# Cross-layer tower on eight cores: the first two blocks in one phase of 20 units, layer 1's weights loaded by SyncE

### Which function is being tuned?

```
e = stack([tbl_f[ids[:, f]] for f in 39 fields], axis=1)      # (1024, 39, 16)
x0 = xk = e
for W in [f0, f1, f2]:                                        # each W: (g * 39, 128)
    b, f, d = x0.shape
    g = xk.shape[1]
    z = einsum('bfd,bgd->bfgd', x0, xk).reshape(b, f * g, d)
    cur = einsum('bpd,pm->bmd', z, W)
    outs.append(cur)
    xk = cur
z = sum(concatenate(outs, axis=1), axis=-1)                   # (1024, 384)
h = relu(concatenate([z, dense_ctx], axis=1) @ W_top1 + b_top1)
h = relu(h @ W_top2 + b_top2)
y = h @ W_top3
```

### What does the change do?

Blocks 0 and 1 now run as one phase of 20 units. It begins with six units of block 0 and then mixes the two (START); block 1's columns, rotation, z and layer 0 move to other places between them, and so do the next blocks' in phases 1 and 2. Block 1's columns and base have PSUM of their own (a bank of u_ps). SyncE loads layer 1's weights in eight pieces behind the indices; ScalarE loads w0 without waiting for the indices. VectorE adds w0's two halves before the third spread and does w1_low(0) after z; GpSimd does w1_low of pieces 2 to 7, after gathers 10, 11 and 12. Thirteen gathers instead of 15 stand ahead of the units, and the rest are spread anew. TensorE has six warm-up products instead of ten at the start and two after each placing of columns.

The diff, cut to its core ("..." marks what is left out):

```diff
@@ -56,8 +56,8 @@
...
-GATHERS_BEFORE = 15
-GATHERS_IN = [4, 3, 5, 5, 5, 5, 0, 0, 0, 0]
+GATHERS_BEFORE = 13
+GATHERS_IN = [0, 4, 7, 6, 6, 6, 0, 0, 0, 0]
 assert GATHERS_BEFORE + sum(GATHERS_IN) == sum(GATHERS) and len(GATHERS_IN) == NB
...
@@ -70,17 +70,23 @@
...
 GROUPS = -(-F // FU)
-UNITS = [(b, c, g) for b in range(NB) for g in range(GROUPS) for c in BLOCKS[b]]
-UNIT0 = [sum(GROUPS * len(x) for x in BLOCKS[:b]) for b in range(NB)]
+START = [(0, g) for g in range(6)] + [(1, 0), (1, 1), (1, 2), (0, 6), (1, 3), (0, 7), (1, 4), (1, 5), (0, 8),
+                                     (1, 6), (0, 9), (1, 7), (1, 8), (1, 9)]
+UNITS = [(c, c, g) for c, g in START]
+UNITS += [(b, c, g) for b in range(ONCHIP, NB) for g in range(GROUPS) for c in BLOCKS[b]]
+PHASES = range(1, NB)
+UNITS_IN = {b: [u for u in UNITS if max(u[0], 1) == b] for b in PHASES}
+FIRST_UNIT = [min(i for i, u in enumerate(UNITS) if u[0] == b) for b in range(NB)]
+LAST_UNIT = [max(i for i, u in enumerate(UNITS) if u[0] == b) for b in range(NB)]
 UR = 5
...
 AR = 2
-W1_PIECES = [(0, 8), (8, 16), (16, 24), (24, 32), (32, 36), (36, F)]
+W1_PIECES = [(0, 8), (8, 16), (16, 20), (20, 24), (24, 28), (28, 32), (32, 36), (36, F)]
...
 HR = CR // 2
-WARM_FIRST, WARM_SECOND, WARM_NEXT, WARM_LAST = 10, 1, 1, 2
-W1_BY_POOL = {12: (4, 5)}
+WARM_FIRST, WARM_BETWEEN, WARM_SECOND, WARM_NEXT, WARM_LAST = 6, 2, 1, 1, 2
+W1_BY_POOL = {10: (2, 3), 11: (4, 5), 12: (6, 7)}
 LATE_FROM, LATE_AT_ONCE = 5, 3
@@ -159,25 +165,26 @@
-PE_TURN, PE_G, PE_L0 = 1, 9.5, (5, 6, 8)
-DVE_Z, DVE_M0, DVE_SUMS = (0, 0.5, 1.5), 8, 8.5
+TURN_AT, COLS_AT = {1: 6.5, 2: 5}, {1: 6.5, 2: 5.5}
+Z_AT = {1: (7, 7.5, 8), 2: (5, 5.5, 6.5), 3: (1, 1.5, 2.5)}
+L0_AT = {1: (8, 8.5, 9), 2: (7, 7.5, 8.5)}
+M0_AT, SUMS_AT = {1: (9.5, 9.5), 2: (8.5, 8.5)}, {1: 9.5, 2: 9}
+PE_G, ACT_G, PE_G_FIRST, ACT_G_FIRST = 9.5, (9.5, 9.5), 5, (6, 6.5)
 POOL_JOIN = 0
-ACT_COLS, ACT_M0, ACT_G = 1, 7.5, (9.5, 9.5)
-FIRST_TURN, FIRST_ROT, FIRST_M0, FIRST_DIAG = 1, 3, (8, 8), 6
-FIRST_SPREAD, FIRST_COLS = 0, 1
-FIRST_Z, FIRST_L0 = (3, 3, 4), (6, 7, 8)
-W1_AFTER = {1: (2,), 4: (3,)}
-ACT_DIAG, MERGE_LATER = 6.5, 3
+ACT_DIAG, ACT_DIAG_FIRST, MERGE_LATER = 6.5, (1, 3), 3
+
+SECOND_PLACE, SECOND_ROT, SECOND_L0, SECOND_Z, SECOND_M0 = 2, 3, 5, 3, 6
+HIGH_AT = {2: (4,), 4: (5,), 8: (6, 7)}
...
-    return int(tenths * len(BLOCKS[b]) * GROUPS / 10)
-
-
-def parts_at(b, tenths, first):
-
-    return [t if b == 0 else place(b, t) for t in (first if b == 0 else tenths)]
+    return int(tenths * len(UNITS_IN[b]) / 10)
+
+
+def parts_at(b, table, usual):
+
+    return [place(b, t) for t in table.get(b, usual)]
...
@@ -310,9 +319,9 @@
...
             lo, hi = W1_PIECES[p]
-            half = (lo + hi + 1) // 2
-            eng.dma_start(w1_in[:, lo:half], a["w1"][:, lo:half]).then_inc(s_w1_in[p], 16)
-            eng.dma_start(w1_in[:, half:hi], a["w1"][:, half:hi]).then_inc(s_w1_in[p], 16)
+            for f in range(lo, hi, FU):
+                n = min(FU, hi - f)
+                eng.dma_start(w1_in[:, f:f + n], a["w1"][:, f:f + n]).then_inc(s_w1_in[p], 16)
...
@@ -323,7 +332,9 @@
...
-        base_ps = m0_ps[:, 2 * P:3 * P]
+        cols_ps = [m0_ps[:, 0:F], u_ps[:, UR - 1, 0:F]]
+        base_ps = [m0_ps[:, 2 * P:3 * P], u_ps[:, UR - 1, P:2 * P]]
+        spare_ps = u_ps[:, UR - 2, 0:P]
...
@@ -382,6 +393,8 @@
...
             sp.dma_start(ids[:, :, IDS_FIRST:], a["ids"][:, :, IDS_FIRST:]).then_inc(s_ids, 16)
+            for p in range(len(W1_PIECES)):
+                load_w1(sp, p)
             store_x(ONCHIP)
...
@@ -461,20 +474,18 @@
...
                     w1_low(p)
-            for b in range(NB):
-                mine = [u for u in POOLED if u[0] == b]
+            for b in PHASES:
+                mine = [u for u in UNITS_IN[b] if u in POOLED]
                 for n, u in enumerate(mine):
...
                         gather(*todo.pop(0))
-                    if u[1] in FOLDED and u[1] not in JOINED and u == POOLED_OF[u[1]][-1]:
+                    if u[1] in FOLDED and u[1] != 1 and u == POOLED_OF[u[1]][-1]:
                         fold(u[1])
-                    if b > 0 and n == POOL_JOIN:
-                        for c in BLOCKS[b - 1]:
-                            if c in JOINED:
-                                fold(c)
+                    if b == ONCHIP and n == POOL_JOIN:
+                        fold(1)
             assert not todo
...
@@ -549,43 +561,49 @@
...
                 lo, hi = W1_PIECES[p]
-                act.wait_ge(s_w1_in[p], 32)
+                act.wait_ge(s_w1_in[p], 16 * -(-(hi - lo) // FU))
                 copy(w1_hi[:, lo:hi], w1_in[:, lo:hi]).then_inc(s_w1_hi, 1)
-            act.wait_ge(s_ids_first, 16)
             load_w0(act, w0, a["w0"])
-            load_w1(act, 0)
             load_w0(act, w0_swapped, a["w0_swapped"])
-            for p in range(1, len(W1_PIECES)):
-                load_w1(act, p)
-            w1_high(0)
+            act.wait_ge(s_warm, 1)
+            copy(warm[:], warm[:])
             move_cols(0)
             copy_base(0)
+            w1_high(0)
             w1_high(1)
...
             w1_high(3)
-            act.wait_ge(s_masks, 16)
-
-            for b in range(NB):
-                for n, u in enumerate(x for x in UNITS if x[0] == b):
+
+            for b in PHASES:
+                for n, u in enumerate(UNITS_IN[b]):
+                    if b == 1 and n == SECOND_PLACE:
+                        move_cols(1)
+                    for p in HIGH_AT.get(n, ()) if b == 1 else ():
+                        w1_high(p)
+                    if b == 1 and n == SECOND_PLACE:
+                        copy_base(1)
+                    if b == 1 and n == SECOND_M0:
+                        m0_high(1)
                     if b + 1 < NB:
-                        if n == place(b, ACT_COLS):
+                        if n == place(b, COLS_AT.get(b, 1)):
                             move_cols(b + 1)
-                        if b == 0 and n == FIRST_ROT:
-                            copy_base(1)
-                        if n == (place(b, ACT_M0) if b > 0 else FIRST_M0[0]):
+                        if n == place(b, M0_AT.get(b, (7.5, 8))[0]):
                             m0_high(b + 1)
-                    if n == (FIRST_DIAG if b == 0 else place(b, ACT_DIAG) if b + 1 < NB else 0):
+                    for early in range(ONCHIP):
+                        if b == ONCHIP and n == place(b, ACT_DIAG_FIRST[early]):
+                            act.wait_ge(s_masks, 16)
+                            diagonal(early)
+                    if b >= ONCHIP and n == (place(b, ACT_DIAG) if b + 1 < NB else 0):
                         diagonal(b)
                     for j in range(2):
-                        if 0 < b < NB - 2 and n == place(b, ACT_G[j]):
+                        if b == ONCHIP and n == place(b, ACT_G_FIRST[j]):
+                            move_g(0, j)
+                        if ONCHIP <= b < NB - 2 and n == place(b, ACT_G[j]):
                             move_g(b - 1, j)
...
                         weigh(u)
-                    if b == 0 and n == 1:
-                        w1_high(4)
-                        w1_high(5)
             for b in range(NB - 3, NB):
...
@@ -723,47 +741,51 @@
...
+            nc.vector.memset(warm[:], 0.0).then_inc(s_warm, 1)
             selectors()
...
             spread_rows(0, 1)
+            dve.wait_ge(s_w0_in, 64)
+            nc.vector.tensor_tensor(w0[0:KR], w0[0:KR], w0_swapped[0:KR], ALU.add).then_inc(s_w0, 1)
             spread_rows(0, 2)
             wrap_cols(0)
-            w1_low(0)
-            dve.wait_ge(s_w0_in, 64)
-            nc.vector.tensor_tensor(w0[0:KR], w0[0:KR], w0_swapped[0:KR], ALU.add).then_inc(s_w0, 1)
             for p in range(NP):
                 products(0, p)
+            w1_low(0)
             w1_low(1)
             m0_low(0)
+            for i in range(GATHERS[1]):
+                spread_rows(1, i)
             layer0_sums(0)
-            for b in range(NB):
-                for n, u in enumerate(x for x in UNITS if x[0] == b):
-                    if b == 0 and n == FIRST_SPREAD:
-                        for i in range(GATHERS[1]):
-                            spread_rows(1, i)
-                    if b == 0 and n == FIRST_COLS:
+            for b in PHASES:
+                for n, u in enumerate(UNITS_IN[b]):
+                    if b == 1 and n == SECOND_PLACE - 1:
                         wrap_cols(1)
+                    if b == 1 and n == SECOND_Z:
+                        for p in range(NP):
+                            products(1, p)
+                    if b == 1 and n == SECOND_M0 - 1:
+                        m0_low(1)
+                        layer0_sums(1)
                     if b + 1 < NB:
                         for p in range(NP):
-                            if n == parts_at(b, DVE_Z, FIRST_Z)[p]:
+                            if n == parts_at(b, Z_AT, (0, 0.5, 1.5))[p]:
```

(67 more changed lines are left out.)

### What did one profiled run look like?

One profiled execution on the slowest core, in us unless ns is written; L12 is line 12 of the kernel. 1 busy time (PEld: TensorE's weight loads), 2 busy tenths in 40 slices (PEclk: granted clock), 3 DMA queues, 4 the chain that ended last, 5 costly groups with the idle time before them and its releaser, 6 DMA issues.

```text
span 194.3 us, 3160 instructions; the slowest of 8 cores (190.4 to 194.3 us)
## 1 busy us (share of the span) xinstructions
PE 178.2 (92%) x884; PEld 144.4 (74%) x884; DVE 136.8 (70%) x382; ACT 122.8 (63%) x432; POOL 139.4 (72%) x128
## 2 busy tenths in 40 slices
PE   0926698999999999999999999999999999979995
PEld 0826587787778878877887787768878878868994
DVE  0119267697895997699689949994998798983012
ACT  0033176385875895798579767965896998872002
POOL 3777228899997799999999998998797398270000
PEclk9985559999999999999999999999999999999999
DMA  1998562264245103972393149532300000000000
GB/s 26 230 290 203 43 159 53 22 142 79 23 106 111 17 8 72 265 218 25 92 266 74 14 104 267 136 91 32 106 0 0 2 0 5 2 0 0 3 0 0
DMA packets 32086, 15.97 MB, mean 82 GB/s; under 512 B 20647, under 2 KB 29892, under 8 KB 32068
## 3 DMA queue, kind: packets, MB, share of 16 engines
q1 hardware_dynamic: 28456, 12.03, 27.2%
q10 hardware_dynamic: 2268, 3.42, 6.3%
q0 software_dynamic: 1344, 0.32, 2.9%
HBM read 14.64 MB, written 1.12 MB: 81 GB/s over the span
## 4 chain that ended last, share of the span: by engine, by line
PE 84%; DMA 4%; issue 4%; another core or an unknown queue 3%; DVE 2%; ACT 1%; POOL 1%; DVEq 0%; ACTq 0%
PE u_ps L848 21%; PE u_ps L849 19%; PE u_ps L852 19%; PE m_ps L828 12%; PE g_ps_low L877 5%; PE g_ps_low L867 3%; DMA emb<-in_tables,at_row 3%; PE u_ps L882 1%; DMA ids<-in_ids 1%; PE m_ps L817 1%; DVE z L620 1%; PE m_ps L882 1%; POOL emb L401 1%; PE m_ps L794 1%
## 5 line engine op out<-in xcount | busy, mean ns | idle before, releaser
L483 ACT ACTIVATE prod<-u_ps,x_cols 128x128 f32<-128x128 f32 x300 | 85.9, 379 | 29.6 <-PE u_ps L852 24.4
L679 DVE SCALAR_TENSOR_TENSOR acc_v<-u_ps,x_cols,acc_v 128x128 f32<-128x128 f32 x284 | 78.1, 339 | 18.3 <-issue 18.1
L848 PE MATMUL u_ps<-w_hi,m_hi 128*128 128x512 f32 (+1 forms) x160 | 70.0, 438 | 2.8 <-ACT m_hi L483 1.7
L424 POOL TENSOR_TENSOR acc_p<-acc_p,prod 128x512 f32<-128x512 f32 (+1 forms) x50 | 63.4, 1269 | 12.1 <-DVE prod L687 4.0
L849 PE MATMUL u_ps<-w_lo,m_hi 128*128 128x512 f32 (+1 forms) x160 | 63.0, 393 | 0.0
L852 PE MATMUL u_ps<-w_hi,m_lo 128*128 128x512 f32 (+1 forms) x160 | 62.9, 393 | 0.0
L401 POOL DMA_INDIRECT emb<-in_tables,at_row x42 | 47.4, 1129 | 8.4 <-issue 4.8
L848 PEld LDWEIGHTS u_ps<-w_hi,m_hi 128*128 128x128 f32 x160 | 30.4, 190 | 13.1 <-DVE acc_v L679 3.5
L852 PEld LDWEIGHTS u_ps<-w_hi,m_lo 128*128 128x128 f32 x160 | 30.4, 190 | 6.6
L849 PEld LDWEIGHTS u_ps<-w_lo,m_hi 128*128 128x128 f32 x160 | 30.6, 191 | 5.0
L828 PE MATMUL m_ps<-z,w 120*128 120x256 f32 (+1 forms) x140 | 30.5, 352 | 0.7 <-issue 0.7
(11 more groups left out here) (73 smaller groups left out, 135.2 us busy)
## 6 DMA issues: line engine op xcount, KB each, us to landing
x_rot<-x_block SPq DMA_DIRECT2D x6, 480.0 KB, 7.9
x_rot<-x_block SPq DMA_DIRECT2D x6, 360.0 KB
g<-in_w ACTq DMA_DIRECT2D x8, 256.0 KB
w<-in_w SPq DMA_DIRECT2D x4, 512.0 KB
x_block<-emb SPq DMA_DIRECT2D x24, 32.0 KB
wt<-in_wt SPq DMA_DIRECT2D x1, 768.0 KB
x_rot<-x_block SPq DMA_DIRECT2D x6, 120.0 KB
emb<-in_tables,at_row POOLq DMA_INDIRECT x42, 3.3
```

The costliest lines, as they stand in the source:

```text
L424: nc.gpsimd.tensor_tensor(acc_p[:, slot, 0:n], before, prod[:, POOLED.index(u) % PR, 0:n], ALU.add)\
L483: return nc.scalar.activation(dst, src, ACT.Copy, **kw)
L679: nc.vector.scalar_tensor_tensor(acc, u_ps[:, i % UR, M * f:M * (f + 1)], x_cols[:, c, FU * g + f:FU * g + f + 1], acc, ALU.mult, ALU.add)\
L848: nc.tensor.matmul(bank, m_hi, w_hi, start=True, stop=False)
```

### How fast was the old version?

| | before |
|---|---|
| median of 3 runs | 196.28 us (196.04 to 199.34) |
| the profiled execution | 196.15 us |
| its span on the slowest core (core 1) | 194.3 us; the others 190.4 to 193.7 |
| PE, DVE, ACT, POOL busy | 178.2, 136.8, 122.8, 139.4 us |
| mean granted TensorE clock of core 1 | 0.956 |
| chain that ended last, PE's share | 84% |
| gathers (L401) | 42, median 3.3 us from issue to landing |

### What was expected?

The prediction took TensorE to bound the kernel nearly everywhere (busy 130.74 of 132 us from 48 to 180 us); 1.1 + 0.3 + 0.7 + 0.6 = 2.7 us turns 196.3 into 193.6 us, range 191.2 to 196.4.

### Did it help?

New time over old: 1.090, so slower.

| | before | after |
|---|---|---|
| ratio of the comparable executions | 1 | 1.090 (95% interval 1.0855 to 1.0949) |
| the profiled execution | 196.15 us | 213.83 us |
| spans of the cores | 190.4 to 194.3 us | 203.4 to 212.0 us |
| PE busy, slowest core | 178.2 of 194.3 us | 180.3 of 212.0 us |
| chain that ended last: PE, DMA | 84%, 4% | 56%, 11% |

The change made the kernel 9% slower; a gain of 2.7 us was forecast.

A forecast was written before the change was run, and what follows sets the result against it.

The forecast's parts named there:

- Later z, columns and loads in blocks 1 and 2 leave block 4's 8 us load just enough time.: Blocks 1 and 2: the later places were expected still to leave time for block 4's 8 us load; no cost counted.
- The gain at the start: Before about 35 us: 1.1 + 0.3 + 0.7 + 0.6 = 2.7 us, reaching the end if no later unit waits.
- The sum of w0: Before z of the first unit: w0's sum moves earlier and w1_low later, which saves 1.1 us.
- The gathers' second rows: Start: gathers stay the first link, second e_x at 13.14 us; counted zero, plus or minus 1.5 us.
- the fall: Clock at half from 15 to 28.9 us: the fall stays, the rise may come a little sooner, 0.6 us.
- The strongest way to slower: Early weights delay first gathers by 5 us, GpSimd's w1_lo or block 4's load adds 2: 200.6 us; slower 0.06.
- the flood of weights: Start: early weight loads delay the first gathers by 5 us, the first part of the slower case.
- Its second half: Slower case, second part: GpSimd's pieces of w1_lo or block 4's load add another 2 us.

### Why was the prediction wrong?

It forecast 193.6 us, a gain of 2.7 us at the start, all of which was to reach the end. The kernel became 9% slower. Its sum is added up rightly, but it holds only terms of the start and none for what feeds the blocks behind it.

- **The step that failed: "Later z, columns and loads in blocks 1 and 2 leave block 4's 8 us load just enough time."** It counted the load and not the gathers in front of it. A gather is an indirect load of embedding rows that GpSimd issues; SyncE stores the rows to DRAM and loads them back rotated as x_rot, which TensorE then needs. The change issues 17 gathers by the end of block 1 where the kernel before issued 22 (13 + 4 against 15 + 4 + 3), and puts six pieces of w1_low (the low part of layer 1's weights) into GpSimd's queue instead of two, 7.4 us of its time instead of 2.2 to 2.6. Block 4's last gather was issued at 61.9 to 68.3 us instead of 45.7 to 49.4; its load took 5.5 us and landed at 78.2 us on the slowest core, and TensorE stood still for 6.59 us there and 3.94 us for block 5.
- **The main cause of the 9% is this: GpSimd issues the gathers of blocks 3 to 5 too late.** On the eight cores the waits for x_rot add up to 6.7 to 10.6 us; before the change there are none. With the gathers spread as before, four pieces of w1_low back on VectorE and ScalarE's rounding of the last pieces moved ahead, no core waited for x_rot and the changed kernel took 1.014 (1.002 to 1.027) times the time before instead of 1.090. With the late gathers alone put into the kernel before, the same waits appeared (5.41 and 6.66 us on one core, 11.0 to 17.6 us in all) and the median was 231.89 us, part of it by a lower granted clock; the one core that kept 0.943 and waited 12.1 us took 209.7 us. With nine gathers in the first phase instead of four, and nothing else, the ratio was 1.038 and no wait for x_rot was left, but GpSimd's additions came late and TensorE waited 4.4 us for one: the queue of GpSimd, not the count alone, is what binds. The Trainium skill, page "DMA: Bandwidth & Descriptors", section "Issuing engine by pattern", assigns indirect transfers to GpSimd; the trace agrees, all 42 gathers stand in its queue, among its additions.
- **Each hole costs more than its length.** Between 40 and 110 us TensorE was busy 56.4 us on the slowest core (core 3) and 70.0 us on the slowest before (core 1). The 13.6 us of idle time are 6.59 and 3.94 us for x_rot, 1.99 us for z and 1.05 us for m_hi. The clock costs more on top, in the parts of that stretch in which TensorE worked:

```profile
40.00:71.60 31.60, 28.56 (x121) 21.71 (x119) 26.50 (x63) 19.63 (x77) 28.06 (x25) 0.95 0.23 42
...
78.20:97.80 19.60, 19.58 (x84) 15.62 (x84) 15.27 (x42) 12.76 (x46) 12.88 (x13) 0.91 0.21 28
...
101.70:110.00 8.30, 8.26 (x30) 6.64 (x31) 7.20 (x19) 4.14 (x15) 6.13 (x6) 0.79 0.60 151
```

By (1 - clock) x length that is 1.6 + 1.8 + 1.7 = 5.1 us of work lost, an estimate from these rows. 13.6 + 5.1 us, less 2.1 us for the three units of 0.7 us that core 3 was ahead of core 1 at 40 us (15 instead of 12), make 16.6 of the 17.7 us by which the span of the slowest core grew. The Trainium skill, page "TensorE: Matmul & The Clock Gate", section "HAM oscillation — how this bites in real kernels", describes a kernel whose waits for DMA throw TensorE back to its lower clock; the trace agrees, with 0.74 in the 6.6 us of the first wait and 0.79 in the 8.3 us behind the second.
- **The gain at the start was sized well in one part and missed two others.** The sum of w0 left the path as forecast (13.07 us instead of 16.65). The gathers' second rows reached VectorE within 1.2 us of before on every core (12.86 us on core 3, before 13.46), though the first came 2 to 3 us later. The forecast expected the clock to stay at half until the first units, and took the fall to be at 15 us where the trace has 0.50 from 13 us on. After the change layer 0's 14 products of block 0 took 1.7 to 1.9 us on five of the eight cores, where they took 3.3 us or more on every core before, and m_hi started there at 19.5 to 21.6 us (before 21.5 to 22.4); which part of the new start does this was not tried. On the other three cores m_hi started at 24.1 to 24.9 us, 1.4 to 1.6 us later than before, behind waits of 2 to 4 us before base_sb and z in which no engine was at work. By 40 us 15 or 16 units were done on every core instead of 12 to 15, on core 1 15 instead of 12, so up to three units of 0.7 us were won by then. The late m_hi is not what made the kernel slow: with the weight loads put back on ScalarE it started at 19.8 to 23.0 us on all cores, and the ratio was still 1.087.
- **The strongest way to slower was the wrong one.** It named the flood of weights and a delay of the first gathers. With all weight loads put back on ScalarE behind the indices the ratio was 1.087 (1.079 to 1.095) instead of 1.090. Its second half, GpSimd's w1_low and block 4's load, was the right place, priced at 2 us where the waits for x_rot alone were 10.5.
- **The new places of z, columns and layer 0 are no cause of the loss.** They bring the waits of 1.99 us for z and 1.05 us for m_hi, but with only them put back, the cores at the usual clock took 211 to 216 us instead of 203 to 212 and the waits for x_rot grew to 14.7 to 19.7 us: the new places had hidden part of the lateness. With the gathers early the medians were 201.53 us with the new places and 203.08 with the old.

What stays open is the remaining 1.4%. With the gathers early most cores need 191 to 195 us, as before, but two or three wait at the start, m_hi coming at 23 to 28 us, and take up to 200. This happened with SyncE's loads and with ScalarE's; in the profiled execution before the change it is smaller, 1.6 to 2.2 us on cores 0, 1 and 3. What these cores wait for is not known: on core 3 of the changed kernel the profile lists no transfer of instructions before 30 us either. The mixed phase and the rest of the new start were not tried apart. The forecast gain did not come through on the other cores either: with the new places the four fastest took 192.1 to 192.8 us, and on them TensorE waited 0.8 us for z, up to 1.0 us for m_hi and 1.1 to 1.4 us until VectorE had emptied PSUM banks, where it waited 0.2 to 0.3 us for banks before the change.

### What carries over to other kernels?

When work is moved between stages, count for every later stage the whole chain that feeds it, from its first issue, and read in which queue that issue stands: a gather behind an addition is late even where the DMA engines are idle. An engine at 72% busy, as GpSimd was before the change, can still be the one that cannot take 5 us more (7.4 instead of 2.2 to 2.6 us of w1_low) in one stretch. And where the metric is the slowest core, read a start stage on all cores before pricing it from one.

### What did the runs show of the hardware that was not expected?

- The same product z (120 x 768) took 2.10 and 2.00 us on VectorE where a GpSimd addition of 1.29 us had just begun (at 59.3 and 62.4 us) and 0.95 us while GpSimd had no addition (at 81.4 us). It is not always VectorE that pays: at 78.20 us z took 1.00 us, and the GpSimd addition that began behind it, at 78.45, took 1.06 us, where the same addition took 0.46 us at 56.45 us:

```profile
59.30 1.29 POOL L437 TENSOR_TENSOR acc_p<-acc_p,prod 128x512 f32<-128x512 f32 x1
59.31 2.10 DVE L638 TENSOR_TENSOR z<-x_rot 120x768 f32<-120x768 f32 x1
...
78.20 1.00 DVE L638 TENSOR_TENSOR z<-x_rot 120x768 f32<-120x768 f32 x1 [6.07 <-DMA x_rot<-x_block]
78.45 1.06 POOL L453 TENSOR_TENSOR m<-half 128x128 f32<-128x128 f32 x1
...
81.40 0.95 DVE L638 TENSOR_TENSOR z<-x_rot 120x768 f32<-120x768 f32 x1
```

- Waits at the start, on some cores and not on others of the same program, for which the profile names no engine: with the gathers early and the old places, core 5 took 7.9 us from the turning of the base (16.20 us) to z (24.05 us), and core 0 of the same execution 1.1 us.
- Layer 0's 14 products of block 0 took 1.7 to 1.9 us on five cores after the change, at a granted clock of 1.00 on core 7, and 3.33 us on core 3 of the same execution, which had waited 3.59 us for z just before.
